# The last two first-stage experts split by batch halves and interleaved with the first turns of attention layer 1

### What does this kernel compute?

```python
def reference(x, ctx_1024, mask, ...):        # x, ctx_1024: (8, 256, 256) float32; mask: (8, 1, 256, 256) bool
    x = x + _L0_xattn_ref(_layernorm(x), ctx_1024, ctx_1024, mask, ...)
    x = x + _L0_ffn_ref(_layernorm(x), gate_w, w1, w2)
    x = x + _L1_xattn_ref(_layernorm(x), ctx_1024, ctx_1024, ..., time_decay)
    x = x + _L1_ffn_ref(_layernorm(x), ...)
    return x

def _L0_xattn_ref(query, key, value, mask, ...):     # 16 heads of 16
    scores = jnp.einsum('bhqd,bhkd->bhqk', q, k) / jnp.sqrt(16.)
    attn = jax.nn.softmax(jnp.where(mask, scores, -jnp.inf), axis=-1)
    return jnp.einsum('bhqk,bhkd->bqhd', attn, v).reshape(B, S, 256) @ Wo + bo

def _L0_ffn_ref(x, gate_w, w1, w2):                  # 8 experts, w1 (8, 256, 1024), w2 (8, 1024, 256)
    cap = 64                                         # per expert and batch
    probs = jax.nn.softmax(jnp.einsum('BTC,CE->BTE', x, gate_w), axis=-1)
    top_p, top_idx = jax.lax.top_k(jnp.transpose(probs, (0, 2, 1)), cap)
    xin = jnp.take_along_axis(x[:, None, :, :], top_idx[..., None], axis=2)
    h = jax.nn.gelu(jnp.einsum('BElC,ECH->BElH', xin, w1), approximate=False)
    y = jnp.einsum('BElH,EHC->BElC', h, w2) * top_p[..., None]
    return jnp.zeros((B, T, C), x.dtype).at[b_idx, top_idx].add(y)

# _L1_xattn_ref: the same attention with scores + (-time_decay * |i - j|), no mask
# _L1_ffn_ref: h = self_attention(layer_norm(x)); x = x + h;
#              x + moe(layer_norm(x)): top 2 of 8 experts per token, 512 slots an expert, relu
```

### What does the change do?

Experts 6 and 7 of the first stage are done in two halves of 256 slots, batches 0 to 3 and batches 4 to 7. The first halves run to the end. The hidden matmuls of the second halves are issued before layer 1's first projection, and the four remaining output tiles after that projection and between the scores of batch 0. The sums are loaded in two parts. Attention scratch moves from WREG to XINT and YALL, `UALL` gets a tensor of its own, the normed rows get a double buffer `XN` in place of `XNall`, and the weights of the first two experts of each stage are loaded during attention turns.

```diff
-        XNall = sb("XNall", [P, NT, C])
+        UALL = sb("UALL", [P, NT, C])
...
-        CTX = [carve(WREG, 512 * r, CT, T) for r in range(2)]
-        CD = carve(WREG, 3072, 2, 2, T, dt=BF16)
-        DROW = carve(WREG, 3584, 2, T, dt=BF16)
-        XNT = carve(WREG, 5120, CT, T)
-        QK32 = carve(WREG, 5632, 2, TT, T)
-        QKFLAT = carve(WREG, 5632, 2, TT * T)
-        XNS = carve(WREG, 6656, TT, C)
-        OQ = carve(WREG, 7680, 2, T)
+        XNS = carve(XINT, 0, TT, C)
+        XNT = carve(XINT, 512, CT, T)
+        QK32 = carve(XINT, 1024, 2, TT, T)
+        QKFLAT = carve(XINT, 1024, 2, TT * T)
+        CTX = [carve(YALL, 6144 + 512 * r, CT, T) for r in range(2)]
+        OQ = carve(YALL, 7168, 2, T)
+        CD = carve(YALL, 2048, 2, 2, T, dt=BF16)
+        DROW = carve(YALL, 2560, 2, T, dt=BF16)
+        XN = [carve(YALL, 5120 + 512 * r, TT, C) for r in range(2)]
 
         MASKU = [carve(YALL, 256 * r, 2, TT, T, dt=U8) for r in range(2)]
         BMK = [carve(YALL, 512 + 512 * r, 2, TT, T, dt=BF16) for r in range(2)]
-        UALL = carve(XINT, 0, NT, C)
-        PT = {layer: [carve(XINT, 4096 + 1024 * r, 2, TT, T) for r in range(2)]
-              + [carve(YALL if layer == 2 else XINT, 2048 + 1024 * r, 2, TT, T) for r in range(2)] for layer in range(3)}
+        PT = [carve(XINT, at + 1024 * r, 2, TT, T) for at in (4096, 2048) for r in range(2)]
...
+        def pieces():
+
+            yield from (("t", 0), ("h", 0), ("t", 1))
+            for e in range(NE - 3):
+                yield ("h", e + 1)
+                yield from (("o", e, 0), ("o", e, 1), ("o", e, 2), ("t", e + 2), ("o", e, 3))
+            e = NE - 3
+            yield ("h", e + 1, 0)
+            yield from (("o", e, 0), ("o", e, 1), ("o", e, 2), ("t", e + 2), ("o", e, 3))
+            yield from (("h", e + 2, 0), ("o", e + 1, 0), ("o", e + 1, 1), ("o", e + 2, 0), ("o", e + 2, 1))
+            yield from (("h", e + 1, 1), ("h", e + 2, 1), ("o", e + 1, 2), ("o", e + 1, 3), ("o", e + 2, 2), ("o", e + 2, 3))
+            yield from (("t", NE), ("h", NE), ("t", NE + 1))
+            for e in range(NE, 2 * NE):
+                if e + 1 < 2 * NE:
+                    yield ("h", e + 1)
+                yield from (("o", e, 0), ("o", e, 1), ("o", e, 2))
+                if e + 2 < 2 * NE:
+                    yield ("t", e + 2)
+                yield ("o", e, 3)
+
+        AT, BANK_FREE = {}, {}
+        count, used = [0, 0], [0] * ST
+        for piece in pieces():
+            if piece[0] == "o":
+                AT[piece] = count[1]
+                BANK_FREE[piece] = used[piece[2]]
+                count[1] += 1
+                used[piece[2]] = count[1]
+            else:
+                AT[piece] = count[0]
+                count[0] += CT if piece[0] == "t" else FT
+
+        def halved(e):
+
+            return NE - 2 <= e < NE
+
+        def turned_at(e):
+
+            return AT["t", e] + CT
+
+        def hidden_at(e):
+
+            return (AT["h", e, 1] if halved(e) else AT["h", e]) + FT
+
+        def out_at(e, st):
+
+            return AT["o", e, st] + 1
+
+        def hidden_part(e, half):
+
+            return ht[:, e % 2] if half is None else ht[:, half, :, 2 * P * (e % 2):2 * P * (e % 2) + 2 * P]
...
+                    if q.n == NB + 1:
+                        held(p_y, out_at(NE - 1, 3))
...
+            def load_w1(e):
+
+                if e >= 2:
+                    held(p_h, hidden_at(e - 2))
+                sp.dma_start(W1[e % 2], w1[e // NE, e % NE].rearrange("(a p) f -> p a f", p=P)).then_inc(s_w1[e % 2], 16)
+
+            def load_w2(e):
+
+                if e >= 2:
+                    held(p_y, out_at(e - 2, 3))
+                sp.dma_start(W2[e % 2], w2[e // NE, e % NE].rearrange("(f p) c -> p f c", p=P)).then_inc(s_w2[e % 2], 16)
+
+            def first_weights(k, e):
+
+                if k in (0, 2):
+                    load_w1(e + k // 2)
+                if k in (1, 3):
+                    load_w2(e + k // 2)
...
+                first_weights(t.n - 1, 0)
...
+            def load_sums(st):
+
+                held(s_sum[st], 16 * NE)
+                sp.dma_start(Xall[:, bass.ts(st, 2 * TT), :], total1[st].rearrange("(i p) c -> p i c", p=P)).then_inc(s_xl[st], 16)
+
+            def load_decay(r):
+
                 for w, dst in ((0, QS), (1, KS)):
                     sp.dma_start(dst[r][KSTK + NPART:KSTK + NPART + KDEC, :, :],
-                                 decay_rows[:, w].unsqueeze(1).to_broadcast([KDEC, NH, T])).then_inc(s_drow, 16)
-            for st in range(ST):
-                held(s_sum[st], 16 * NE)
-                sp.dma_start(Xall[:, bass.ts(st, 2 * TT), :], total1[st].rearrange("(i p) c -> p i c", p=P)).then_inc(s_xl[st], 16)
-            attention_rounds_12(sp, body)
+                                 decay_rows[:, w].unsqueeze(1).to_broadcast([KDEC, NH, T])).then_inc(s_drow[r], 16)
+
+            def body_12(t, *layers):
+                body(t, *layers)
+                if t.n == NB - 3:
+                    load_sums(0)
+                    load_sums(1)
+                    held(p_y, out_at(NE - 1, 1))
+                    held(s_dec, 16)
+                    load_ones(0)
+                    load_decay(0)
+                if t.n == NB - 1:
+                    load_ones(1)
+                    load_decay(1)
+                    load_sums(2)
+                    load_sums(3)
+                first_weights(t.n - 2 * NB, NE)
+
+            attention_rounds_12(sp, body_12)
...
+            for e in range(NE - 2):
                 sums_0(e)
-                if e + 2 < NE:
-                    inputs_0(e + 2)
+                inputs_0(e + 2)
                 scatters_0(e)
-
-            attention_rounds_12(pool, body)
-
-            pool.wait_ge(s_rows2, 16 * NB)
+            sums_0(NE - 2)
+            scatters_0(NE - 2, (0, 1))
+            sums_0(NE - 1, (0, 1))
+            scatters_0(NE - 1, (0, 1))
+
+            def body_12(t, *layers):
+                body(t, *layers)
+                if t.n == NB - 2:
+                    scatters_0(NE - 2, (2, 3))
+                    sums_0(NE - 1, (2, 3))
+                if t.n == NB - 1:
+                    scatters_0(NE - 1, (2, 3))
+
+            attention_rounds_12(pool, body_12)
...
+            turned(0)
+            hidden(0)
+            turned(1)
+            for e in range(1, NE - 2):
+                hidden(e)
+                turned(e + 1)
+            hidden(NE - 2, 0)
+            turned(NE - 1)
+            hidden(NE - 1, 0)
+            hidden(NE - 2, 1)
+            hidden(NE - 1, 1)
...
+                if t.phase and t.n == NB - 1:
+                    expert_out_0(NE - 1, (2,))
...
+            expert_out_0(NE - 2, (0, 1))
+            expert_out_0(NE - 1, (0, 1))
+
+            def body_12(t, *layers):
+                body(t, *layers)
+                if t.n == NB - 2:
+                    expert_out_0(NE - 2, (2, 3))
...
+                        if t.phase and t.n == NB - 1 and hp in (1, 4):
+                            outputs(NE - 1, 2 + hp // 4)
...
+                half = st // 2 if halved(e) else None
+                if st == 0 or (halved(e) and st == 2):
+                    pe.wait_ge(a_h, AT[("h", e) if half is None else ("h", e, half)] + FT)
                     pe.wait_ge(s_w2[par], 16 * (e // 2 + 1))
                 bk = (PS[0], PS[1], PO, PM)[st]
-                wait(pe, v_y, ST * e + st - 3)
+                wait(pe, v_y, BANK_FREE["o", e, st])
+                src = hidden_part(e, half)
+                at = (st if half is None else st % 2) * P
...
+            hidden(NE - 2, 0)
+            all_outputs(NE - 3)
+            hidden(NE - 1, 0)
+            for e in (NE - 2, NE - 1):
+                for st in range(2):
+                    outputs(e, st)
+
+            def body_12(t, *layers):
+                if t.n == NB - 2:
+                    hidden(NE - 2, 1)
+                    hidden(NE - 1, 1)
+                    pe.wait_ge(v_y, out_at(NE - 1, 1))
+                body(t, *layers)
+                if t.n == NB - 2:
+                    outputs(NE - 2, 2)
+                    outputs(NE - 2, 3)
+
+            attention_rounds_12(pe, body_12)
```

More of the change, by code:

```diff
@@ L239, in bass_two_layer_cross_attention_moe @@
         YS = carve(YALL, 6144, ST, C)
-        B2B = [carve(YALL, 7168 + 256 * r, C) for r in range(2)]
-        B1S = [carve(YALL, 7680 + FT * r, FT) for r in range(2)]
+        B2B = [carve(XINT, 3072 + 256 * r, C) for r in range(4)]
         MARK = [carve(XINT, 512 * e, TT, NB, CAP0, dt=BF16) for e in range(NE)]
@@ L345, in bass_two_layer_cross_attention_moe @@
         s_nml = [sem(f"negmax_loaded{r}") for r in range(2)]
-        s_rows1 = sem("router_rows_stored")
+        s_rows1 = [sem(f"router_rows_stored{r}") for r in range(2)]
         s_res1 = sem("residual_rows_stored")
@@ L366, in bass_two_layer_cross_attention_moe @@
         s_dec = sem("decay_rows_stored")
```

(144 more changed lines are left out.)

75 lines of the change are left out of this document (35 added, 40 removed).

### What does the profiler show before the change?

The page is one execution under the profiler, slowest core; times in us unless marked ns, Lnnn a source line. Parts: engine busy times, 40 slices in busy tenths (PEclk is TensorE's granted clock), DMA queues, the critical chain, the costliest instruction groups (busy, mean ns, idle before and its releaser), DMA issues.

```text
span 1318.3 us, 18361 instructions
## 1 busy us (share of the span) xinstructions
PE 1099.5 (83%) x6530; PEld 725.7 (55%) x6552; DVE 599.6 (45%) x2176; ACT 412.3 (31%) x560; POOL 405.0 (31%) x352
## 2 busy tenths in 40 slices
PE   3798898739999999478999888888887369999996
PEld 2355565424666767346666566555554236566665
DVE  4687767570000000145666777687866621111111
ACT  2244344303211221115444334454444122222220
POOL 5433332023334343221221222232221051334433
PEclk9699999858999999769999999999998679999998
DMA  6644533062233341463333432234441421444321
GB/s 182 173 110 123 144 102 105 18 199 81 105 119 116 120 135 61 103 161 82 82 102 92 111 77 74 73 90 114 126 115 34 152 91 49 144 128 119 124 80 39
DMA packets 94749, 140.26 MB, mean 106 GB/s; under 512 B 17672, under 2 KB 74831, under 8 KB 94660
## 3 DMA queue, kind: packets, MB, share of 16 engines
q1 hardware_dynamic: 85444, 114.52, 30.6%
q0 software_dynamic: 9216, 24.58, 6.0%
HBM read 103.41 MB, written 35.66 MB: 105 GB/s over the span
## 4 chain that ended last, share of the span: by engine, by line
PE 59%; DVE 19%; issue 8%; DMA 7%; ACT 4%; POOL 1%; SPq 1%; POOLq 0%; DVEq 0%; ACTq 0%
PE PTT L1566 14%; PE PS L1577 7%; PE PS L1371 6%; PE PO L1430 6%; DVE JUNK L1070 6%; PE PTT L1415 4%; PE PM L1577 4%; PE PO L1577 4%; PE PM L1450 3%; DVE MX L1065 3%; PE PS L1394 3%; DMA YALL<-in_b 3%; ACT XINT L779 2%; DVE WREG L950 2%; PE PS L1379 2%
## 5 line engine op out<-in xcount | busy, mean ns | idle before, releaser
L1566 PE MATMUL PTT<-YALL,WREG 128*128 128x512 f32 x512 | 228.5, 603 | 8.7 <-ACT STK L837 5.0
L779 ACT ACTIVATE XINT<-PTT 128x1024 f32<-128x1024 f32 x160 | 161.0, 1025 | 100.5 <-PE PTT L1415 65.8
L1394 PE MATMUL PS<-STK 96*128 96x256 bf16 x768 | 143.6, 288 | 55.0 <-DVE MX L1070 28.1
L1566 PEld LDWEIGHTS PTT<-YALL,WREG 128*128 128x128 f32 x512 | 98.2, 193 | 130.0 <-issue 117.9
L1415 PE MATMUL PTT<-STK 99*128 99x256 bf16 (+1 forms) x768 | 137.6, 277 | 19.2 <-ACT XINT L779 11.7
L569 POOL TENSOR_TENSOR RSTD<-VE,POWH 128x2 f32<-128x2 f32 x48 | 34.3, 715 | 350.7 <-DVE VE L913 350.4
L1394 PEld LDWEIGHTS PS<-STK 96*128 96x128 bf16 x768 | 56.2, 99 | 140.3 <-DVE MX L1070 62.9
L1070 DVE CUSTOM_DVE_ANT_0 JUNK<-PS,XINT 128x256 bf16<-128x256 f32 x256 | 94.9, 417 | 53.8 <-PE PS L1394 53.0
L1577 PE MATMUL PS<-WREG,STK 128*128 128x256 f32 x512 | 113.1, 379 | 0.0
L1577 PEld LDWEIGHTS PS<-WREG,STK 128*128 128x128 f32 x512 | 97.3, 190 | 19.2 <-issue 6.7
L1070 DVE CUSTOM_DVE_ANT_0 JUNK<-PS,YALL 128x256 bf16<-128x256 f32 x256 | 94.1, 418 | 30.1 <-issue 20.8
(11 more groups left out here) (194 smaller groups left out, 1611.2 us busy)
## 6 DMA issues: line engine op xcount, KB each, us to landing
WREG<-in_w SPq DMA_DIRECT2D x32, 1024.0 KB, 5.8
query_key_parts<-QKP SPq DMA_DIRECT2D x24, 768.0 KB, 3.7
STK<-query_key_parts SPq DMA_DIRECT2D x96, 192.0 KB, 3.5
STK<-query_key_parts SPq DMA_DIRECT2D x96, 128.0 KB, 3.4
STK<-query_key_parts SPq DMA_DIRECT2D x96, 64.0 KB, 3.8
WREG<-in_ctxT SPq DMA_DIRECT2D x16, 256.0 KB, 3.5
WQKV<-in_wqkv SPq DMA_DIRECT2D x3, 768.0 KB, 5.3
Xall<-in_x SPq DMA_DIRECT2D x8, 256.0 KB, 6.7
```

Of the source, the lines that this page charges most:

```text
L779: nc.scalar.activation(PT[lc][pr % 4].rearrange("p h a t -> p (h a t)"), PTT[pr % 2][:, :, :].rearrange("p h k -> p (h k)"), ACT.Exp).then ...
L1394: ins = mm(bk[:, h * T:(h + 1) * T], QS[q.par][0:KSTK, 2 * hp + h, a * P:(a + 1) * P], KS[q.par][0:KSTK, 2 * hp + h, :], start=True, stop= ...
L1566: ins = mm(PTT[j // 2][:, j % 2, :], W1[par][:, c, f * P:(f + 1) * P], ZT[par][:, c, :], start=(c == 0), stop=(c == CT - 1))
```

### How fast was the old version?

| What | Before |
|---|---|
| Median of 3 runs | 1319.22 us (1317.68 to 1321.39) |
| The profiled execution's own time | 1320.66 us |
| Its span | 1318.3 us |
| TensorE matmul busy | 1099.5 us, 83% |
| VectorE busy | 599.6 us, 45% |
| ScalarE busy | 412.3 us, 31% |
| GpSimd busy | 405.0 us, 31% |
| Chain that ended last | TensorE 59%, VectorE 19%, issue 8%, DMA 7%, ScalarE 4% |

### What happened to the run time?

Faster: a run takes 1.6% less time than it did.

The kernel after takes 1297.92 us (1293.49 to 1303.06) against 1318.45 us before (the median of four runs); the ratio is 0.9844, 95% interval 0.9820 to 0.9868, so 20.5 us less.

The account below looks back on a forecast made before the run. TensorE was taken to bound the expert stage, and only latency the stretch from there to attention layer 1. The terms 28 + 2.6 + 1.5 - 2.5 gave about 30 us off, 1289 us, range 1279 to 1304.

Parts of the forecast that it names:

- the start of layer 1: Hole between the first expert stage and attention layer 1: sums of batches 0 to 3 complete about 28 us earlier.
- the context load: Ahead of batch 0's projection: the load no longer stands behind the sums, worth 1 to 2 us.
- The clock did what was said: First wait before layer 1: clock stays up, batch 0's 16 projection matmuls take near 3.8 us instead of 6.46.
- All of it fits, so I count the full 28 us: Hidden halves fill 15.7 us before projection; two output tiles fit before the scores, two in the VectorE-set score turn.
- the half clock that the prediction had feared: Hole before layer 1: TensorE at half speed, moved 28 us take 56; kernel near 1324 us; slower had chance 0.04.
- the early weights: Attention turns: 1 MB expert weight loads can delay small row loads; with SyncE's queue, 2 to 3 us back.
- SyncE's queue: It waits for the last scatters before serving the next turn; with the weight loads, 2 to 3 us back.
- they add no wait: Moved buffers, no place named: the prediction saw no added wait from them and gave them no time.
- 28 + 2.6 + 1.5: Gains at layer 1's start: 28 us moved matmuls, 2.6 faster projection of batch 0, 1.5 context load.

### Why the range held and the sum behind it did not

**The cause of the 20.5 us.** The interleaving of experts 6 and 7 with layer 1 is the largest part, but only about half: with both experts done whole and all the rest of the change kept, the kernel took 1307.41 us, against 1297.92 us with it. The other half comes from parts of the change that its name does not tell. Loading batch 0's context and the sums of batches 0 to 3 first, alone in the old kernel, took it from 1319.14 to 1312.98 us. Loading the hidden biases once, and the output biases into four buffers, took it alone from 1317.4 to 1313.02 us. The early weights of the first two experts cost: without them in the first stage the new kernel took 1294.42 us. Added by medians this is 9.5 + 6.2 + 4.4 - 3.5 = 16.6 us. About 4 us stay open. They may lie with the biases: from the last row load of the attention turns to the end the five kernels with the new bias loads took 6 to 10 us less than the two with the old ones. The moved buffers were not run alone.

**Right: the start of layer 1, as a total.** The prediction had batch 0's projection start 28 us sooner by the moved matmuls and 1 to 2 by the context load. It came 28.8 us sooner, counted from the first expert. The clock did what was said: TensorE had worked without a gap, the granted clock was 1.00 in place of 0.50, and the 16 projection matmuls took 3.47 us instead of 6.46. The Trainium skill, TensorE: Matmul & The Clock Gate, section What's actually happening, has the array clock at 1.2 or 2.4 GHz by how busy the engine has been; the two windows agree with it, 0.50 and 1.00 of full speed. How the 28.8 us split is less clear. With whole experts and the new order of loads 8.2 us of them were already there, and TensorE's gap behind the last expert was 6.6 us instead of 13.1. The interleaving added 20.6 us: four tiles (14.1 us) no longer stood ahead of the projection, and the hidden halves filled the gap of 6.6 us. But the halves, 13.8 us long, would have filled the old gap too. The order of the loads and the interleaving thus remove in part the same wait, and the interleaving needs part of the new order: the sums of batches 4 to 7 are complete only after the tiles inside the turns. So the 9.5 us are its worth on top of the new order; on the old one it was not run.

**Wrong: "All of it fits, so I count the full 28 us".** This step failed. The prediction put two output tiles (7 us) into batch 0's score turn as free, since VectorE sets the length of that turn. In it TensorE writes scores into two banks in turn and VectorE reads them, so VectorE cannot work far ahead: it stood still 5.21 and 2.16 us while TensorE did its tiles of 5.98 and 3.62 us. The turn grew from 13.6 to 22.0 us. Of these 8.4 us, 2.4 are the half clock that the prediction had feared for the whole wait between the two stages; it came for one of the moved tiles only, at a granted clock of 0.60. Nor were the tiles free in the other place that was tried: ahead of the scores, where the turn was back at 14.7 us, they pushed batch 1's projection from 537.75 to 543.50, the row load (24 KB, for which the shifted scores wait) took 8.65 us instead of 6.04, and the kernel took 1296.39 us, only 1.5 us less, which is within the noise. By the third full turn the interleaving is worth 11.3 us of its 20.6: the row load there comes 308.9 us behind the end of the first expert's hidden matmuls, and 320.2 us with whole experts. In these two traces 6.0 us are left at the last row load of the two layers (673.1 against 679.2), where the medians have 9.5; what takes the rest in later turns was not traced.

**Mis-sized: the early weights.** Together with SyncE's queue they were put at 2 to 3 us. They cost 3.5 us by the medians and about 4 in the traces, where the row loads behind a weight load took 4.27 to 7.72 us; the one with no weights ahead of it took 2.70.

**Missed: the biases, and perhaps the buffers.** The prediction did not count the biases, though the page before had the row: ScalarE's relu line idle 96.8 us, 56.2 of it for `YALL<-in_b`, and that load with 3% on the chain that ended last. They were worth 4.4 us by the medians. Of the moved buffers it said that they add no wait. The four kernels that have them were 1 to 3 us later than the other three already at a row load ahead of the first weight load (81.5 to 83.2 us against 80.0 to 80.5); whether the buffers do it is not shown.

So the forecast of 1289 us was 9 us too low, and 1297.92 us was inside its range of 1279 to 1304 us partly by luck. For the start of layer 1 it had counted 28 + 2.6 + 1.5 = 32.1 us; 20.0 were left at the third full turn, 12 us short, 8.4 of them from the score turn. The biases, which it had not counted, gave 4.4 us back or more; without these 4.4 the kernel would have ended near 1302 us, at the edge of the range. The two profiled runs add up in the same way: 6.76 us lost up to the end of the first expert's hidden matmuls, 17.24 won from there to the last row load of the attention turns, 7.02 won behind it, 17.5 us in all.

### What carries over to other kernels?

Before work is moved into a hole, ask what made the hole. Here half of the wait was an order of loads, and putting first what the next stage needs first gained 5 to 6 us with no work moved at all. Two parts of a change that fill the same hole are not worth their sum, so test each with the other in place and without. Idle time inside a loop in which two engines hand each other a few buffers is not free room: a piece longer than the other engine's backlog is added to the loop. And a large load that nobody waits for should not be issued just ahead of a small one that a turn waits for; both can be read off the rows of SyncE's queue.

### What did the runs show of the hardware?

- A 24 KB row load took 2.70 us with no weight load ahead of it and 7.72 us when a 1 MB load had been issued 0.6 us ahead of it on the same queue; behind twelve loads of stacked rows, three of constants and decay rows and two of sums it took 8.65 us. The Trainium skill, DMA: Bandwidth & Descriptors, section Queues, rings and completion order, says that on each DMA engine "descriptors are consumed in ring order", though a later one may finish its write before an earlier one; these times agree with the first half, and the second was not seen here.
- 16 output matmuls of one shape took 5.98 us at a granted clock of 0.60, where TensorE had stood still for 6.37 us just ahead of the first scores and had done only short pieces since, and 3.62 us ten microseconds later at a granted clock of 1.00.
